# Moving part of a causal mask into the unused rows of packed score products

## What was changed

With 72 rows used, 128 - 72 = 56 rows of a score product (NM) are free. They now hold a mask for the last 56 key positions: on the side of q a matrix with -1e30 where the query comes before the key, on the side of k a 1 at the key of the row. Four transfers copy these rows once into the two pack buffers, for all 16 heads, after the expert weights have been used; the packed pieces move to rows 56 to 127, and the score products run over 128 rows. The mask product covers the first 72 keys of each of the four heads, 288 columns, and stands behind the four score products instead of ahead of them; the first score product now starts the bank.

```diff
--- before.py
+++ after.py
@@ -43,6 +43,7 @@
     GB = 4
     GM = 2
     NP = 3
+    NM = P - NP * NP * (D // H)
 
     with ExitStack() as ctx:
         def sb(name, shape, dt=F32):
@@ -91,7 +92,8 @@
         ident = sb("ident", [P, P])
         ident_bf = sb("ident_bf", [P, P], BF16)
         ones = sb("ones", [P, P])
-        causal = sb("causal", [P, HG, P], BF16)
+        causal = sb("causal", [P, HG, P - NM], BF16)
+        edge = sb("edge", [NM, 2, P], BF16)
         minus_half = sb("minus_half", [P, 1])
         rank = sb("rank", [P, B, NE])
 
@@ -145,7 +147,7 @@
 
         residue = sb("residue", [P, 2, P])
         pieces = [sb(f"pieces{i}", [P, 3 * NP - 1, P], BF16) for i in range(2)]
-        packed = [ew[i][0:NP * NP * DH2, :].bitcast(BF16).rearrange("p (c h t) -> p c h t", c=2, h=H) for i in range(2)]
+        packed = [ew[i][:, :].bitcast(BF16).rearrange("p (c h t) -> p c h t", c=2, h=H) for i in range(2)]
         q2p, k2p = [p[:, 0] for p in packed], [p[:, 1] for p in packed]
         q2_dram = [nc.dram_tensor(f"q2_dram{b}", [P, NP, P], BF16).ap() for b in range(B)]
         k2_dram = [nc.dram_tensor(f"k2_dram{b}", [NP, P, NP, P], BF16).ap() for b in range(B)]
@@ -191,6 +193,7 @@
         f1_mm, x2T_done, hA_done, x2b_done = sem("f1_mm"), sem("x2T_done"), sem("hA_done"), sem("x2b_done")
         var_done, rstd_done, y_done, yT_done = sem("var_done"), sem("rstd_done"), sem("y_done"), sem("yT_done")
         u_done, qk_done, v_done, split_done = sem("u_done"), sem("qk_done"), sem("v_done"), sem("split_done")
+        ld_edge = sem("ld_edge")
         ca_done, pack_out = sem("ca_done"), sem("pack_out")
         ld_pack = [sem(f"ld_pack{i}") for i in range(2)]
         oT2_done, out2_psum, u2_done, varz_done, rstdz_done = (sem("oT2_done"), sem("out2_psum"), sem("u2_done"),
@@ -359,6 +362,10 @@
             sp.dma_start(mw1[:, :], moe_w1).then_inc(ld_moe, 16)
             sp.dma_start(mw2[:, :, :], moe_w2.rearrange("(c p) d -> p c d", p=P)).then_inc(ld_moe, 16)
 
+            for i in range(2):
+                for c in range(2):
+                    sp.dma_start(packed[i][0:NM, c], edge[:, c:c + 1, :].broadcast_to([NM, H, P])).then_inc(ld_edge, 16)
+
             def pack(a):
                 src, rows = pieces[a % 2], NP * DH2
                 sp.wait_ge(split_done, 2 * (a + 1))
@@ -369,7 +376,7 @@
                 if a >= 2:
                     sp.wait_ge(scores[1], NG * (a - 1))
                 for turn in range(NP):
-                    part = slice(turn * rows, (turn + 1) * rows)
+                    part = slice(NM + turn * rows, NM + (turn + 1) * rows)
                     sp.dma_start(q2p[a % 2][part, :, :],
                                  q2_dram[a].rearrange("(h d) i t -> (d i) h t", d=DH2)).then_inc(ld_pack[a % 2], 16)
                     sp.dma_start(k2p[a % 2][part, :, :],
@@ -406,7 +413,12 @@
             g.memset(minus_half[:, :], -0.5).then_inc(const_done, 1)
             link(g.memset(causal[:, :, :], 0.0))
             g.affine_select(out=causal[:, :, :], in_=causal[:, :, :], compare_op=ALU.is_ge, fill=NEG, base=0,
-                            pattern=[[0, HG], [-1, P]], channel_multiplier=1).then_inc(const_done, 1)
+                            pattern=[[0, HG], [-1, P - NM]], channel_multiplier=1).then_inc(const_done, 1)
+            link(g.memset(edge[:, :, :], 0.0))
+            link(g.affine_select(out=edge[:, 0, :], in_=edge[:, 0, :], compare_op=ALU.is_ge, fill=NEG, base=NM - P,
+                                 pattern=[[1, P]], channel_multiplier=-1))
+            g.affine_select(out=edge[:, 1, :], in_=edge[:, 1, :], compare_op=ALU.not_equal, fill=1.0, base=NM - P,
+                            pattern=[[1, P]], channel_multiplier=-1).then_inc(const_done, 1)
             for e in range(NE):
                 g.memset(rank[:, :, e:e + 1], float(NE - e)).then_inc(const_done, 1)
             pool.wait_ge(xTw_done, 4)
@@ -564,7 +576,7 @@
 
             def gate_out(grp):
                 pe.wait_ge(gate_q, grp + 1)
-                pe.wait_ge(const_done, 4 + NE)
+                pe.wait_ge(const_done, 5 + NE)
                 mm(gate_bank[grp][:, GB:GB + GB * 4], ones[:, :], gq[:, :, :], start=True, stop=True).then_inc(gate_mm, 1)
 
             for k in range(group_jobs):
@@ -696,13 +708,14 @@
                 else:
                     pe.wait_ge(exp_done[1], m - 1)
                 into = score2_bank(m)
+                pe.wait_ge(ld_edge, 64)
                 pe.wait_ge(ld_pack[b % 2], 96 * (b // 2 + 1))
-                mm(into[:, :], ident_bf[:, :], causal[:, :, :], start=True, stop=False)
                 for j in range(HG):
                     head = NG * j + g
-                    last = mm(into[:, j * P:(j + 1) * P], q2p[b % 2][:, head, :], k2p[b % 2][:, head, :],
-                              start=False, stop=(j == HG - 1))
-                last.then_inc(scores[1], 1)
+                    mm(into[:, j * P:(j + 1) * P], q2p[b % 2][:, head, :], k2p[b % 2][:, head, :],
+                       start=(j == 0), stop=False)
+                mm(into[:, :].rearrange("p (h k) -> p h k", h=HG)[:, :, 0:P - NM], ident_bf[:, :], causal[:, :, :],
+                   start=False, stop=True).then_inc(scores[1], 1)
 
             def values2(b, g):
                 m = b * NG + g
```

## The program it belongs to

```python
q, k, v = jnp.split(x @ c_attn_w, 3, axis=-1)        # H = 16 heads, hd = 8
q = q.reshape(b, t, H, hd).transpose(0, 2, 1, 3)     # k and v likewise
att = jnp.einsum('bhqd,bhkd->bhqk', q, k) / jnp.sqrt(jnp.asarray(hd, x.dtype))
causal = jnp.tril(jnp.ones((t, t), bool))
att = jnp.where(causal, att, jnp.asarray(-jnp.inf, att.dtype))
att = jax.nn.softmax(att, axis=-1)
y = jnp.einsum('bhqk,bhkd->bhqd', att, v)
```

## The kernel as it stood

| | us |
|---|---|
| median of 3 executions | 357.27 (355.76 to 358.12) |
| the profiled execution | 355.79 |
| span of its profile | 353.3 |
| TensorE (PE) busy | 323.5 (92%) |
| weight loads (PEld) busy | 248.0 (70%) |
| VectorE (DVE) busy | 191.8 (54%) |
| ScalarE (ACT) busy | 198.1 (56%) |
| GpSimd (POOL) busy | 112.8 (32%) |

### Profiler output for the unedited kernel

The page is one execution under the profiler, slowest core; times in us unless marked ns, Lnnn a source line. Parts: engine busy times, 40 slices in busy tenths (PEclk is TensorE's granted clock), DMA queues, the critical chain, the costliest instruction groups (busy, mean ns, idle before and its releaser), DMA issues.

```text
span 353.3 us, 7518 instructions
## 1 busy us (share of the span) xinstructions
PE 323.5 (92%) x2508; PEld 248.0 (70%) x2524; DVE 191.8 (54%) x590; ACT 198.1 (56%) x697; POOL 112.8 (32%) x169
## 2 busy tenths in 40 slices
PE   8999999999999789998899999879998799989886
PEld 7457866665797667776677776658786677777776
DVE  1721234523233775768456486586765875753653
ACT  1222123253554547478596785895858588966242
POOL 2010200011222145446546555565344433330100
PEclk9999999999999999999999999999999999999999
DMA  4996560520006011414141130411305041000000
GB/s 128 305 345 206 178 187 1 153 65 0 2 0 239 0 29 48 87 60 77 32 93 28 58 64 19 106 34 46 70 2 108 6 98 31 0 18 0 17 1 17
DMA packets 47657, 26.13 MB, mean 74 GB/s; under 512 B 22788, under 2 KB 44164, under 8 KB 47492
## 3 DMA queue, kind: packets, MB, share of 16 engines
q1 hardware_dynamic: 47188, 25.58, 27.0%
q10 hardware_dynamic: 432, 0.08, 0.1%
HBM read 21.97 MB, written 3.67 MB: 73 GB/s over the span
## 4 chain that ended last, share of the span: by engine, by line
PE 68%; DVE 13%; ACT 11%; issue 7%; POOL 0%; DVEq 0%; ACTq 0%; POOLq 0%
PE bank L599 6%; PE bank L535 6%; PE bank L774 5%; PE bank L635 5%; PE bank L659 5%; PE pair L617 4%; PE bank L549 4%; PE bank L511 4%; PE bank L602 3%; PE pair L756 3%; PE bank L515 3%; PE bank L756 3%; PE bank L650 2%; ACT sw L919 2%; ACT prob L919 2%
## 5 line engine op out<-in xcount | busy, mean ns | idle before, releaser
L426 POOL TENSOR_TENSOR prob<-prob,rinv 128x512 f32<-128x512 f32 x32 | 33.3, 1040 | 90.8 <-DVE rinv L1128 90.7
L919 ACT ACTIVATE prob<-pair,negmax 128x128 f32<-128x128 f32 x128 | 45.0, 364 | 20.0 <-DVE negmax L1119 20.0
L929 ACT ACTIVATE probT<-bank 128x512 f32<-128x512 f32 x60 | 35.8, 597 | 5.6 <-PE bank L635 5.4
L774 PE MATMUL bank<-hid_all,xTw 128*128 128x128 f32 x256 | 35.2, 282 | 2.0 <-ACT xTw L948 1.1
L774 PEld LDWEIGHTS bank<-hid_all,xTw 128*128 128x128 f32 x256 | 31.8, 191 | 5.9 <-issue 3.7
L1119 DVE TENSOR_REDUCE negmax<-pair 128x4 f32<-128x512 f32 x32 | 22.0, 689 | 23.0 <-PE pair L617 22.9
L1197 DVE SCALAR_TENSOR_TENSOR sT<-bank,wtok,sT 128x128 f32<-128x128 f32 x64 | 19.4, 344 | 15.8 <-PE bank L774 15.7
L919 ACT ACTIVATION_READ_ACCUMULATOR prob<-pair,negmax 128x1 f32 x128 | 26.0, 204 | 0.0
L617 PE MATMUL pair<-k,q 64*128 64x128 f32 x256 | 22.9, 297 | 3.4 <-ACT prob L919 3.3
L426 POOL TENSOR_TENSOR ew<-ew,rinv 128x512 f32<-128x512 f32 x16 | 16.7, 1042 | 26.5 <-DVE rinv L1128 26.5
L617 PEld LDWEIGHTS pair<-k,q 64*128 64x128 f32 x256 | 16.8, 186 | 11.0 <-ACT prob L919 5.7
(11 more groups left out here) (183 smaller groups left out, 729.2 us busy)
## 6 DMA issues: line engine op xcount, KB each, us to landing
ew<-in_L_cond_expert_wi SPq DMA_DIRECT2D x8, 512.0 KB, 3.8
ew<-in_L_cond_expert_wo SPq DMA_DIRECT2D x8, 512.0 KB, 5.2
k_dram<-pieces SPq DMA_DIRECT2D x24, 96.0 KB, 1.8
ew<-q_dram SPq DMA_DIRECT2D x24, 96.0 KB
ew<-k_dram SPq DMA_DIRECT2D x24, 96.0 KB
hid_all<-in_L_ffn_w SPq DMA_DIRECT2D x1, 1024.0 KB, 4.8
sw<-in_L_cond_share_wi SPq DMA_DIRECT2D x3, 256.0 KB, 4.5
sw<-in_L_cond_share_wo SPq DMA_DIRECT2D x3, 256.0 KB, 5.4
```

The lines of the kernel that those rows point to most:

```text
L426: g.tensor_tensor(part, part, rinv[t][b % 2][:, heads].unsqueeze(2).broadcast_to([P, HG, P]), ALU.mult).then_inc(norm_done[t], 1)
L774: last = mm(moe_bank(k)[:, bb * P:(bb + 1) * P], hM[k % 4][:, (c * GM + bb) * P:(c * GM + bb + 1) * P], mw2[:, e * MC + c, :], start=(c == ...
L919: last = a_(prob[t][b % 2][:, head, :], shown, ACT.Exp, bias=negmax[t][b % 2][:, head:head + 1], accum_out=rowsum[t][b % 2][:, head:head + 1])
L929: a_(probT[t][m % held][:, :, :], probT_bank(t, m)[:, :], ACT.Copy).then_inc(pT_done[t], 1)
```

## Expected

TensorE was taken to bound the second attention's score steps, 154 to 308 us. At most 2.9 us leave it, about 1 us comes back, about 2 reach the end: 357.3 - 2.0 = 355.3 us, range 353.2 to 357.6.

## Measured

Run time went down by 0.5%.

| | before | after |
|---|---|---|
| median, us (9 executions each) | 356.54 (355.76 to 358.12) | 354.62 (354.15 to 355.67) |
| ratio, 95% interval | | 0.995 (0.9931 to 0.9968) |
| the profiled execution, us | 355.79 | 355.61 |
| span of its profile, us | 353.3 | 353.7 |
| mean granted TensorE clock in it | 0.999 | 0.990 |

The change makes the kernel about 1.9 us faster, half a per cent.

A forecast was written before the change was run, and what follows sets the result against it.

The forecast's parts named there:

- TensorE bounds the stretch, and the product gets 0.09 us shorter: Second attention, 154 to 308 us: mask product falls from 0.21 to about 0.12 us, at most 2.9 us over 32 steps.
- The rows of a product are free: Score products of the second attention: 128 rows in place of 72 take the same time per column, nothing charged.
- About 1 us comes back because weight loads show behind short products: Mask's weight load behind a product of some 58 ns: perhaps 0.02 to 0.04 us shows, about 1 us over 32 steps.
- About 2 of 2.9 us reach the end: Of at most 2.9 us leaving TensorE in 32 score steps, about 2 us were expected to shorten the whole time.
- some steps wait for ScalarE: Some score steps wait for ScalarE before the mask; there a shorter product only becomes a longer wait; no size given.
- The transfers cost nothing: Four new transfers and new constants come well before 154 us, where nothing was seen waiting for them.
- The way to the other side: Transfers delay the first pack, late start 1 us; weight load exposed in full costs 3.2 us; ends at 358.6 us.

## Afterwards

### Why the prediction was right, and where its sum was wrong

The forecast was 355.3 us, 2.0 us less than before, "within 1%" with a chance of 0.80. The measured median is 354.62 against 356.54 us, 1.92 us less; the forecast time is 0.7 us too high because it started from 357.27 us, the median of only three executions of the kernel before. The size of the change is right; the sum behind it is half luck.

**The main cause.** Two separate gains make the difference. The first is the shorter mask product: 224 columns less in each of 32 products. With the mask product of the changed kernel put back to 512 columns, it took 355.50 us against 354.35 us at the same mean granted clock of 0.995, so the columns are worth 1.15 us in time; in a pair of traces in which the clock held, of both kernels with a wait at 120 us filled by throw-away products, the change gained 0.98 us over the stretch of the score steps. The second has nothing to do with the mask: about 0.58 us go outside the recorded span. With only the new constants and transfers added to the kernel before, read by nothing, the span stayed at 353.2 us and the time fell from 355.72 to 355.07 us with the clock held. The changed kernel's time less span is 1.75 to 1.92 us, that of before 2.35 to 2.51 us. Why this part varies with the program was not found.

**TensorE bounds the stretch, and the product gets 0.09 us shorter.** Right. On the chain the product took 0.21 us with 512 columns and 0.12 us with 288; 32 of them are 2.9 us of TensorE.

**The rows of a product are free.** Right: a score product over 128 rows takes 219 ns to its modelled end and over 72 rows 218 ns, and four of them take 0.22 us of the chain against 0.23.

**About 1 us comes back because weight loads show behind short products.** Wrong. With the mask behind the four score products the step takes 0.22 + 0.12 = 0.34 us of the chain, exactly the columns at the former speed: no load shows. And with the 512-column mask behind the products, the step took 0.22 + 0.22 us, as with the mask ahead of them (0.21 + 0.23). The trace of before already pointed there: four score products, each with a weight load of its own of 95 to 100 ns, took 0.23 us together.

**About 2 of 2.9 us reach the end.** This is the term that was mis-sized: 1.0 to 1.15 us reach it. The forecast saw that some steps wait for ScalarE, but its sum spent the missing 1 us on weight loads and left nothing for such waits. In the pair of traces with the clock held, TensorE was busy for 2.87 us less in the stretch and its idle time grew from 13.42 to 15.31 us: 1.9 us of the saving became longer waits. The profile lists 1.4 us of them (13.1 to 14.5 us), mostly before transposes and value products that wait for ScalarE's copies. A TensorE that is busy for 46 of 50 us still meets other engines a few times in each step of the pipeline, and such a meeting can take back what was won since the last one: in the step at 176 us 0.1 us was won and lost again in the next wait. So an error of 1 us one way met one of 1.9 us the other way. Most of what was then missing was made up by the 0.58 us outside the span, which no row of the profile before could show.

**The transfers cost nothing.** Right for the score steps: the four take 9.89 us of the queue's issue time at 107 us, and the first score products come at 155 us. With the transfers and constants added alone to the kernel before, the span was unchanged.

**The way to the other side** (a late first pack and the weight load exposed in full, 358.6 us) did not come: no load shows, and in the pair of traces with the clock held the first score step starts at 153.85 us against 153.97 before.

**What nearly misled the reading.** The two profiled executions differ by only 0.18 us in time, and the span of after is 0.4 us longer. The reason is TensorE's clock: in both kernels TensorE waits 2.03 us for ScalarE at 120 us; in the execution of after the granted clock fell to 0.50 behind that wait, the 1.2 GHz level, until about 128 us, and 1.67 us were lost; in that of before it held at 1.00. The change does not cause this: the kernel before had a mean clock below 0.998 in 27 of 33 executions. Seven throw-away products in that wait made the held clock the usual case in both kernels (8 of 12 before, 7 of 10 after), and with the clock held the two differ by 355.71 - 354.07 = 1.64 us: 1.0 us in the span and 0.57 us outside it, by the medians. Nor is the 1.92 us between the medians made by another mix of clocks: among executions at 0.995 the kernel before takes 356.30 us, the changed kernel with the wide mask 355.50 and the changed kernel 354.35. Of these 1.95 us, 1.15 are the columns' and about 0.57 lie outside the span; the remaining 0.2 us are within the scatter, as the group of before alone runs from 355.86 to 357.09 us. The Trainium skill, "TensorE: Matmul & The Clock Gate", section "What's actually happening", says that the gate has two levels set by recent activity and that its watch runs freely and does not start with the kernel. The two traces agree in the levels (0.50 and 1.00). That one and the same 2.03 us wait came out either way fits a watch that runs freely, but no run here shows that this is the reason.

### What to carry to other kernels

A shorter instruction on the bounding engine is worth its saving only between two waits of that engine: find in the trace what it waits for next, in each step, and count the saving only where nothing ends later; here a third of 2.98 us arrived although TensorE was busy for about 90% of the stretch. Before two profiles are compared, compare their granted clocks and line up one instruction at several places: the offset then shows where time is won and where it is lost. And compare the time less the span as well: a gain can lie where no instruction is recorded.

### What the runs showed of the hardware

Time outside the recorded span depends on the program in ways that its instructions do not show: three small GpSimd instructions added near the start took it from about 2.45 to 2.03 us, four transfers with a semaphore to 2.28 us, both to 1.87 us, steady to within 0.17 us from execution to execution of one kernel. Why was not found.

A single 2.03 us wait in an otherwise busy TensorE can be followed by half the clock: in the changed kernel for some 6 us (0.50 from 122 to 128 us, with the projection of eight products at 2.07 in place of 1.16 us), in two other traces for some 3 us (0.50 from about 124 to 127 us), and in the trace of the kernel before not at all. Filling the wait with products that nobody reads cost the kernel before nothing (355.71 us with the clock held, against 355.72) and made the held clock more frequent, 8 of 12 executions in place of 6 of 33; the changed kernel held it in 7 of 10 with the wait filled and in none of 9 without.
